# Graph attention layer 2: masked maxima of two factors on three engines, in place of step functions and bf16 parts

## The edit

Layer 2 now forms, for each pair of 128 x 1024 tiles of a head, mask times the larger of a row factor (one row per head, spread over the partitions) and a column factor, in f32. A string fixes which engines make a pair: V for VectorE alone (one operation a tile, from PSUM), G for ScalarE (ReLU of the difference, then the lift) and GpSimd (mask). There are 21 V and 11 G pairs a batch. TensorE takes the pairs in the order of the string, with f32 values of 16 columns and a denominator padded to 32. Row factors are made once for all heads, and spread to PSUM by TensorE and, for ScalarE, to SBUF by DMA. The bf16 cuts, the step tiles, the sign tiles, the reductions and the mixing are gone. In layer 3, GpSimd makes the third bf16 parts of q and k in place of VectorE, and the projection of v comes after the first two score tiles.

```diff
+MAKER1 = "VVGV" "VGVV" "GVVG" "VGVV" "GVGV" "VGVG" "VVGV" "VGVV"
+RING1 = 3
+OUT1_AT = {3: 0, 4: 1, 5: 2, 7: 3, 8: 4, 10: 5}
...
# SyncE
+                for h in range(1, H1):
+                    if h >= 5:
+                        sp.wait_ge(over1.sem, over1.at(b, 2 * made_by("G", 4 * (h - 3))))
+                    gam_in[h % 4].by(sp.dma_start(
+                        gam[:, h % 4, :], gamp[h:P:H1, :].unsqueeze(1).broadcast_to([P // H1, H1, N])), 16)
...
# GpSimd
-                split_low(H1, F1, r1, v1[:, :, :, :], 0, POOL_SPLIT)
...
-                for h in range(H1):
-                    gp.wait_ge(t_out.sem, t_out.at(b, h + 1))
...
+                vf1_ready.by(gp.tensor_tensor(vf1[:, :, :, 0:DH1], w1.rearrange("p t (h f) -> p t h f", h=H1),
+                                              vf1[:, :, :, DH1:32], ALU.mult))
+                for k, n in enumerate(GPS_AT):
+                    for odd in range(2):
+                        tile = cut1[2 * (k % RING1) + odd]
+                        gp.wait_ge(lifted1.sem, lifted1.at(b, 2 * k + odd + 1))
+                        cut1_ready.by(gp.tensor_tensor(tile, tile, mask_t[:, 2 * (n % 4) + odd, :], ALU.mult))
...
+                for u in range(2):
+                    gp.wait_ge(resid_ready.sem, resid_ready.at(b, u + 1))
+                    gp.wait_ge(mid_ready.sem, mid_ready.at(b, u + 1))
+                    parts_ready.by(gp.tensor_tensor(parts[:, u, 2, :], resid[:, u, :], parts[:, u, 1, :],
+                                                    ALU.subtract))
...
# ScalarE
-                for h in range(1, H1):
-                    rows(h, 2 * (h % 2), sbc[:, h % 2, :])
-                    signs(h, range(ACT_TILES), sbc[:, h % 2, :], H1, h)
+                capped1.by(act.activation(gamp[:, :].rearrange("p (a n) -> p a n", a=2), ps[:, 4:6, :], ACT.Relu,
+                                          bias=bias1[:, 0:1], scale=SLOPE - 1.0))
+                gam8_ready.by(act.activation(gamp[:, :], gamp[:, :], ACT.Exp, bias=bias3[:, 1:2], scale=-1.0))
...
+                for k, n in enumerate(GPS_AT):
+                    if k in OUT1_AT:
+                        out1(OUT1_AT[k])
...
+                    for odd in range(2):
+                        over1.by(act.activation(cut1[2 * (k % RING1) + odd].rearrange("p (a n) -> p a n", a=2), src,
+                                                ACT.Relu, bias=ew[:, 0, jt + odd, h:h + 1]))
+                    for odd in range(2):
+                        tile = cut1[2 * (k % RING1) + odd]
+                        act.wait_ge(over1.sem, over1.at(b, 2 * k + odd + 1))
+                        lifted1.by(act.activation(tile, tile, ACT.Identity, bias=ew[:, 1, jt + odd, h:h + 1]))
...
# VectorE
-                    for u in range(2):
-                        ve.wait_ge(resid_ready.sem, resid_ready.at(b, u + 1))
-                        ve.wait_ge(mid_ready.sem, mid_ready.at(b, u + 1))
-                        parts_ready.by(ve.tensor_tensor(parts[:, u, 2, :], resid[:, u, :], parts[:, u, 1, :],
-                                                        ALU.subtract))
...
-                split_high(H1, F1, r1, v1[:, :, :, :], 0)
-                split_rest(H1, F1, r1, v1[:, :, :, :])
...
-                for h in range(H1):
-                    ve.wait_ge(rows_out.sem, rows_out.at(b, h + 1))
-                    steps(h, h, sbc[:, h % 2, :])
-                    if h == 0:
-                        g_sums()
-                    else:
-                        t_sums(h - 1)
-                t_sums(H1 - 1)
+                def scaled1(p):
+                    ve.wait_ge(turned1.sem, turned1.at(b, 2 * p + 2))
...
+                    link(ve.tensor_tensor(rd, acc[:, :, :, :, DH1], lone, ALU.add))
+                    link(ve.reciprocal(rd, rd))
+                    for a in range(2):
+                        ins = ve.tensor_tensor(out[:, a, :, 2 * p:2 * p + 2, :], acc[:, a, :, :, 0:DH1],
+                                               rd[:, a, :, :].unsqueeze(3).broadcast_to([P, HT, 2, DH1]), ALU.mult)
+                    hn1_ready.by(ins)
+                for k, n in enumerate(VEC_AT):
+                    h = n // 4
...
+                    if k >= 10 and k % 5 == 0:
+                        scaled1(k // 5 - 2)
+                    if k >= RING1:
+                        ve.wait_ge(pv1.sem, pv1.at(b, 5 * VEC_AT[k - RING1] + 5))
+                    for odd in range(2):
+                        jt = 2 * (n % 4) + odd
+                        made1_ready.by(ve.scalar_tensor_tensor(
+                            made1[:, 2 * (k % RING1) + odd, :],
+                            ps[:, 2 * (h % 2):2 * (h % 2) + 2, :].rearrange("p a n -> p (a n)"),
+                            ew[:, 1, jt, h:h + 1], mask_t[:, jt, :], ALU.max, ALU.mult))
+                scaled1(H1 // 2 - 1)
...
# TensorE
+                def values1(n):
+                    h, g, m = n // 4, n % 4, made_by(MAKER1[n], n)
+                    if MAKER1[n] == "V":
+                        tiles = [made1[:, 2 * (m % RING1) + odd, :] for odd in range(2)]
+                        pe.wait_ge(made1_ready.sem, made1_ready.at(b, 2 * m + 2))
+                    else:
+                        tiles = [cut1[2 * (m % RING1) + odd] for odd in range(2)]
+                        pe.wait_ge(cut1_ready.sem, cut1_ready.at(b, 2 * m + 2))
...
+                    for odd in range(2):
+                        for half in range(2):
+                            c = 64 * odd + 32 * half
+                            ins = pe.matmul(ps[c:c + 32, 4 + h % 2, :], vf1[:, 2 * g + odd, h, :],
+                                            tiles[odd][:, half * HALF:(half + 1) * HALF],
+                                            start=(g == 0), stop=(g == NT // 2 - 1))
+                    pv1.by(ins, 5)
+                for n in range(len(MAKER1)):
+                    h = n // 4
+                    values1(n)
...
+                    if n % 4 == 0 and 0 < h < H1 - 1:
+                        spread1(h + 1)
+                    if n % 4 == 3 and h:
+                        turn1(h - 1)
+                turn1(H1 - 1)
...
-                v_ps.by(rows_of(hT, wqkv[:, 2 * D:3 * D], 4, D, 4))
...
-                for k in range(2 * NT + 2):
+                natural_scores(0)
+                natural_scores(1)
+                v_ps.by(rows_of(hT, wqkv[:, 2 * D:3 * D], 4, D, 4))
+                for k in range(2, 2 * NT + 2):
```

More of the change, by code:

```diff
@@ L54, in masked_late, with made_by @@
     return n % NT in ((1, 3, 4, 5, 7) if n // NT < H1 - 1 else (1, 3, 5))
+def made_by(kind, n):
+    return MAKER1[:n].count(kind)
 def gated_tiles(n):
     return sum(masked_late(k) for k in range(n))
-POOL_SPLIT = 5
 SHIFT, GTOP, QTOP = 40.0, 75.0, 110.0
-ACT_TILES = 6
+FAR = QTOP + SHIFT
+MAKER1 = "VVGV" "VGVV" "GVVG" "VGVV" "GVGV" "VGVG" "VVGV" "VGVV"
+VEC_AT = [n for n in range(len(MAKER1)) if MAKER1[n] == "V"]
+GPS_AT = [n for n in range(len(MAKER1)) if MAKER1[n] == "G"]
+RING1 = 3
+OUT1_AT = {3: 0, 4: 1, 5: 2, 7: 3, 8: 4, 10: 5}
 class Signal:
@@ L141, in program @@
         gsum = sb("gsum", [P, NT, H1, DH1 + 1])
-        csum = sb("csum", [P, H1 * (DH1 + 1)])
+        csumc = sb("csumc", [P, 1])
+        meanw = sb("meanw", [1, D])
+        csum2 = sb("csum2", [P, H1 * (DH1 + 1)])
+        wrow = sb("wrow", [P, 2, P])
+        csum3 = sb("csum3", [1, D + 1])
         stats = sb("stats", [P, NT, 6])
@@ L164, in program @@
         bias3 = sb("bias3", [P, 3])
+        cols = sb("cols", [P, 3])
+        fold = sb("fold", [P, 64])
+        bias1 = sb("bias1", [P, 1])
         ones_k = sb("ones_k", [P, 2], BF16)
@@ L187, in ctx2 @@
                 :, (h % 2) * HALF:(h % 2 + 1) * HALF]
-        sign = parts[:, :, :, :].rearrange("p a b n -> p (a b) n")[:, 0:4, :]
         F1 = DH1 + 1
         F3 = D + 1
-        kview = arena[:, 1, :].bitcast(BF16)
-        r1 = kview[:, 0:NT * H1 * 6 * F1].rearrange("p (t h s r f) -> p t h s r f", h=H1, s=2, r=3, f=F1)
+        vf1 = arena[:, 1, 0:NT * H1 * 32].rearrange("p (t h f) -> p t h f", h=H1, f=32)
+        gam = arena[:, 0, :].rearrange("p (s n) -> p s n", n=N)
+        ctx1 = arena[:, 1, NT * H1 * 32:NT * H1 * 32 + N].rearrange("p (s n) -> p s n", n=HALF)
+        made1 = maps[:, 0:2 * RING1, :]
+        spare1 = parts[:, :, :, :].rearrange("p a b n -> p (a b n)").bitcast(F32).rearrange("p (s n) -> p s n", n=N)
+        cut1 = (maps[:, 6, :], maps[:, 7, :], spare1[:, 0, :], spare1[:, 1, :], spare1[:, 2, :], flat(hn[:, :, :]))
+        gamp = gsum[:, :, :, :].rearrange("p t h f -> p (t h f)")[:, 0:N]
         vf3 = gsum[:, :, :, :].rearrange("p t h f -> p (t h f)")[:, 0:NT * F3].rearrange(
@@ L249, in program @@
         args_ready = signal("args_ready", 2)
[L250 to L255, removed]
+        weights = signal("weights", 3)
+        rows_ps = signal("rows_ps", 3)
+        bias1_ready = signal("bias1_ready", 1)
+        capped1 = signal("capped1", 1)
+        gam8_ready = signal("gam8_ready", 1)
```

(180 more changed lines are left out.)

236 lines of the change are left out of this document (53 added, 183 removed).

## The program it belongs to

```python
# layer 2 (8 heads of 16)
x_proj = einsum('bnd,hdf->bhnf', x, W)
e_src, e_dst = einsum(x_proj, a_src), einsum(x_proj, a_dst)
e = leaky_relu(e_src[..., :, None] + e_dst[..., None, :], 0.2)
e = e + softplus(beta_tilde) * log(prior + 1e-6)      # prior is the 0/1 adjacency
e = where(adj > 0, e, most_negative)
h = einsum('bhij,bhjf->bhif', softmax(e), x_proj)
return h @ W_out.T
# layer 3 (8 heads of 16): masked softmax attention over all 1024 nodes, two layer norms, an MLP
qkv = x @ w_qkv; scores = q @ k.T / 4; attn = softmax(where(adj > 0, scores, -1e9)) ...
```

## The kernel as it stood

| quantity | value |
|---|---|
| median of 3 runs | 3475.64 us (3470.94 to 3476.96) |
| profiled execution, its own time | 3476.08 us |
| span of the profile | 3474.1 us |
| TensorE busy | 2504.4 us (72%) |
| VectorE busy | 2480.2 us (71%) |
| ScalarE busy | 1688.0 us (49%) |
| GpSimd busy | 1455.1 us (42%) |
| chain that ended last | issue 37%, POOL 26%, PE 19%, DVE 11%, ACT 5% |

### Its profile

One profiled execution on the slowest core, in us unless ns is written; L12 is line 12 of the kernel. 1 busy time (PEld: TensorE's weight loads), 2 busy tenths in 40 slices (PEclk: granted clock), 3 DMA queues, 4 the chain that ended last, 5 costly groups with the idle time before them and its releaser, 6 DMA issues.

```text
span 3474.1 us, 51779 instructions
## 1 busy us (share of the span) xinstructions
PE 2504.4 (72%) x16245; PEld 1180.8 (34%) x16245; DVE 2480.2 (71%) x6878; ACT 1688.0 (49%) x1869; POOL 1455.1 (42%) x954
## 2 busy tenths in 40 slices
PE   2677966678756887569785696856967569666795
PEld 1243342422424224242242422333233332424324
DVE  4787657976578766777667785777857778577774
ACT  1463625645346454365443654535645446345462
POOL 1333723446243452435533364333634237243372
PEclk9877978879888898788897888977989779887797
DMA  2001000010000100001000010000100000000100
GB/s 74 7 1 33 6 7 7 1 37 1 7 7 1 37 1 8 7 1 37 1 8 7 4 35 1 8 7 14 24 1 8 7 21 18 1 7 1 27 11 7
DMA packets 47309, 43.12 MB, mean 12 GB/s; under 512 B 14576, under 2 KB 33648, under 8 KB 47024
## 3 DMA queue, kind: packets, MB, share of 16 engines
q1 hardware_dynamic: 43952, 36.42, 4.3%
q10 hardware_dynamic: 3072, 3.15, 0.4%
HBM read 10.03 MB, written 4.19 MB: 4 GB/s over the span
## 4 chain that ended last, share of the span: by engine, by line
issue 37%; POOL 26%; PE 19%; DVE 11%; ACT 5%; POOLq 1%; DVEq 0%; ACTq 0%
POOL maps L491 14%; PE ps L1516 4%; DVE maps L969 2%; PE ps L1240 2%; PE ps L1268 2%; PE ps L1230 2%; PE ps L1221 2%; POOL bufd L453 2%; PE ps L1332 2%; POOL rstd L423 2%; DVE maps L933 1%; POOL arena L478 1%; POOL arena L475 1%; POOL arena L479 1%; ACT parts L580 1%
## 5 line engine op out<-in xcount | busy, mean ns | idle before, releaser
L491 POOL TENSOR_TENSOR maps<-maps,mask_t 128x1024 f32<-128x1024 f32 x304 | 645.9, 2135 | 295.1 <-ACT maps L633 295.1
L633 ACT ACTIVATE maps<-ps,bias 128x1024 f32<-128x1024 f32 x512 | 561.9, 1114 | 310.1 <-PE ps L1412 192.3
L580 ACT ACTIVATE parts<-maps,sd 128x1024 bf16<-128x1024 f32 x384 | 412.1, 1138 | 211.0 <-DVE maps L933 205.0
L1060 DVE CUSTOM_DVE_ANT_0 junk<-ps,block_n,mhalf 128x512 bf16<-128x512 f32 x512 | 359.6, 747 | 71.8 <-issue 69.6
L1412 PE MATMUL ps<-arena 97*128 97x512 bf16 x1024 | 359.5, 395 | 41.6 <-ACT maps L633 41.6
L1060 DVE CUSTOM_DVE_ANT_0 junk<-ps,block_n 128x512 bf16<-128x512 f32 x512 | 334.8, 686 | 65.9 <-issue 61.7
L1379 PE MATMUL ps<-arena 96*128 96x512 bf16 x896 | 363.2, 411 | 13.3 <-DVE mhalf L1060 4.4
L969 DVE SCALAR_TENSOR_TENSOR maps<-ps,nlim_t 128x1024 f32<-128x1024 f32 x256 | 301.5, 1220 | 85.5 <-PE ps L1268 84.3
L593 ACT ACTIVATE maps<-maps 128x1024 f32<-128x1024 f32 x256 | 269.9, 1057 | 149.2 <-DVE maps L969 144.3
L1347 PE MATMUL ps<-arena,maps 128*128 128x102 bf16 x4096 | 254.1, 216 | 111.8 <-DVE maps L936 61.8
L933 DVE TENSOR_TENSOR maps<-parts,nlim_t 128x1024 bf16<-128x1024 bf16 x384 | 305.6, 854 | 15.3 <-ACT parts L580 8.8
(11 more groups left out here) (246 smaller groups left out, 4357.6 us busy)
## 6 DMA issues: line engine op xcount, KB each, us to landing
arena<-parts SPq DMA_DIRECT2D x672, 32.0 KB, 2.0
maps<-in_adj SPq DMA_DIRECT2D x1, 4096.0 KB, 12.7
xin<-in_x SPq DMA_DIRECT2D x8, 512.0 KB, 4.0
out_x<-xr SPq DMA_DIRECT2D x8, 512.0 KB, 3.2
arena<-parts ACTq DMA_DIRECT2D x96, 32.0 KB, 2.0
wqkv<-in_L_gnn_w_qkv SPq DMA_DIRECT2D x1, 192.0 KB, 4.8
ffn<-in_L_gnn_w SPq DMA_DIRECT2D x2, 64.0 KB, 3.5
bufd<-in_L_gnn_a SPq DMA_DIRECT2D x1, 128.0 KB, 3.7
```

The lines of the kernel that those rows point to most:

```text
L491: gated.by(gp.tensor_tensor(tile, tile, mask_t[:, n % NT, :], ALU.mult))
L580: sign_ready.by(act.activation(sign[:, k % 4, :], src, ACT.Sign, bias=sd[:, jt, nh + h:nh + h + 1]))
L633: p2_ready.by(act.activation(maps[:, n % 8, :].rearrange("p (a n) -> p a n", a=2), ps[:, 2 * (n % 2):2 * (n % 2) + 2, :], ACT.Sigmoid, bia ...
L1060: nat_used.by(ve.tensor_tensor_reduce(junk[:, k % 3, :], ps[:, 6 + k % 2, :], block_n[:, it, half * HALF:(half + 1) * HALF], -1.0, half_mi ...
```

## Forecast, written ahead of the run

VectorE was to pace layer 2's tiles: 63 us, plus 9 head and 8 tail, make 80 in place of 106.6, gaining 26.6; with layer 3's 2.5, 29 a batch, 233 over eight, hence 3240 us (3185 to 3320).

## On the chip

The edit saved 8.3% of the run time.

The kernel takes 3185.47 us (median of 4 runs, 3180.99 to 3186.48) in place of 3473.31 us beside it: 288 us less, ratio 0.9168 (95% interval 0.9152 to 0.9184). The profiled execution took 3180.99 us, with a span of 3179.1 us.

A forecast was written before the change was run, and what follows sets the result against it.

The forecast's parts named there:

- the term for layer 3: Layer 3, ahead of the row maxima: 2.49 us of VectorE's work leave its path, counted as 2.5 us a batch.
- What bounded layer 2, and its beginning: Layer 2's first 23.8 us cut bf16 parts on the way to batch end; new head estimated 9 us past old first copy.
- VectorE sets the pace of the tile making: Layer 2's tile stage: VectorE's 56 us of work is the longest stream; losses between streams make it 63 us.
- The tail of layer 2: End of layer 2, up to the residual: estimated at 8 us.
- GpSimd at 2.1 us a tile beside VectorE: Layer 2's tile making: GpSimd masks 22 tiles at 2.135 us each, 47 us.
- The way to a slower kernel: Layer 2: rings serialise the 11 ScalarE and GpSimd pairs, 94 us, stage 111, kernel about 3510 us; slower given 0.03.

## Looking back

### Why the direction was right and the gain too small

The prediction was 3240 us (3185 to 3320), a gain of 233 us: 26.6 us a batch in layer 2 and 2.5 us in layer 3. Measured were 3185 us, at the very edge of the range, and 288 us. The main cause was named rightly: layer 2 lost its long beginning (16.7 us a batch) and shared its tile making among three engines (14.8 us a batch from the first tile to the first sum with the residual). With layer 2 changed alone the kernel gained 230 us, where the prediction had 213 for it. The step that failed is the term for layer 3: 20 us forecast, 60 measured, because it counted VectorE's time alone and nothing for TensorE's wait and clock.

- **What bounded layer 2, and its beginning: right, but for one reading.** The prediction put the cutting into bf16 parts and GpSimd's mixing on the way to the end of the batch. Without them the first tile starts 14.2 us behind the last norm coefficient in place of 30.9, a gain of 16.7 us a batch. The prediction had allowed 16.2 us (9 us past VectorE's old first copy, which stood 7.2 us behind that coefficient), 2 us too many. It read all of the old first 23.8 us as cutting; weighting and cutting the values, from the first to the last of these rows of the kernel before, takes 13.9 us of them, and the rest is copies, maxima, factors and waits:

```profile
1032.70 2.32 DVE L906 TENSOR_TENSOR arena<-v,ew 128x1088 f32<-128x1088 f32 x1
...
1046.02 0.58 DVE L921 TENSOR_TENSOR arena<-arena 128x408 bf16<-128x408 f32 x1
```

- **VectorE sets the pace of the tile making: right.** It was given 56 us of work and, with losses between the streams, 63 us. From the first tile to the last the stage takes 59.7 us, in which VectorE is busy for 53.1 and waits 6.3 us (0.23, 2.14 and 3.93 us) for TensorE, which in turn waits for GpSimd's tiles (3.19 us ahead of the longest). So the losses came nearly as assumed, and it was the work that was put 3 us too high. With all 64 tiles on VectorE the same stretch took 79.7 us with VectorE busy 79.2, and the kernel 3388 us. So the new formula on VectorE alone, together with the layer 3 part, gives only 87 of the 288 us; most of the rest comes from the 22 tiles that ScalarE and GpSimd make (20 us a batch) and from the tail of the layer, which then runs at a better clock (4.8 us a batch).
- **The tail of layer 2, estimated at 8 us from the last tile to the first sum with the residual: met, in part by luck.** It took 8.3 us at a granted clock of 0.87. With the layer 3 part left out, the same matmuls took 11.5 us at 0.58 in most batches, and the prediction had no term for the clock.
- **GpSimd at 2.1 us a tile beside VectorE: right.** It took 2.14 us for a masked tile with VectorE busy beside it, and 4.2 us for the two third parts that VectorE made in 2.5 us. The Trainium skill (GPSIMD Engine Reference, Engine selection) calls GpSimd about twice as slow as VectorE for two-input elementwise work; the trace agrees in order, 1.7 times here. It was worth giving it the work all the same, since it stood idle.
- **The layer 3 term: wrong, 20 us forecast and 60 measured.** The prediction took VectorE's 2.5 us a batch off its path when GpSimd makes the third bf16 parts, and counted nothing else. With layer 2 changed and the layer 3 part left out the kernel took 3245 us, with it 3185; on the old layer 2 the same part was worth 27 us. VectorE's own share is about 2.3 us a batch, 18 us in all. What the prediction left out is that TensorE waits while VectorE makes the parts. The row stood in the trace of the kernel before, and the wait is short after the change:

```profile
1150.06 1.22 PE L1382 MATMUL ps<-parts 16*128 16x512 bf16 x2 [3.07 <-DVE mhalf L1060]
```

```profile
1040.67 0.38 PE L1414 MATMUL ps<-parts 16*128 16x512 bf16 x1 [0.58 <-DVE mhalf L1043]
```

Behind the wait of 3.07 us TensorE ran near its lower clock, at 0.52 of full speed through the 22 us that follow, with layer 2 changed and the layer 3 part left out; without the wait the clock there was about 0.77 in five batches of the kernel after and 0.64 in three. Later stages of unchanged code went along, the tail of layer 2 among them.

- **That the wait costs, and not VectorE's time alone, was tried directly.** Three unused matmuls put into that wait, with the parts still on VectorE, made the kernel faster, from 3245 to 3222 us. So 23.5 of the 60 us came back with nothing taken from VectorE. In the stretch behind the wait the clock was 0.52 without the filling, and with it about 0.60 in four batches and 0.75 in four. The Trainium skill (TensorE: Matmul & The Clock Gate, Part 1) says that "the default state is throttled, and activity releases the throttle"; these runs agree.
- **The way to a slower kernel** (the tile buffers make the pairs of ScalarE and GpSimd run one behind another, 111 us for the stage) did not come: ScalarE, GpSimd and VectorE were busy 49.9, 48.8 and 53.1 us in the same 59.7 us.

What stays open: how a wait in layer 3 reaches stages 100 us later is not shown. With layer 2 changed alone the wait of 3.07 us stands in all eight batches, yet layer 2 of the second batch, behind it, still has the short tail of 8.4 us. Nor do these runs explain why each stage comes at just one of two or three lengths, batch after batch (385.7 us in five of the after batches, 389.1 in two). The masked tiles of layer 3 take 106.1 us at a mean clock of 1.00 or 107.5 to 107.8 us at 0.98 to 0.99; that this too is the clock is likely and was not tried. The filling gave back 23.5 of the 60 us, and some 18 us are VectorE's parts. The rest fits the clock and was not separated: a batch of 392.5 us with the filling is 1.7 us longer in the masked tiles and 3.3 us in layer 4 and layer 1 than one of 385.7 in the kernel after, and in the first 14 us of layer 4 the clock is 0.87 there (first row) and 1.00 in the kernel after (second row):

```profile
444.00:458.00 14.00, 12.27 (x68) 9.42 (x66) 10.96 (x10) 5.47 (x7) 0.00 (x0) 0.87 0.00 1
```

```profile
826.10:840.10 14.00, 12.35 (x83) 9.50 (x82) 12.37 (x11) 5.45 (x7) 0.00 (x0) 1.00 0.00 1
```

### What to carry to other kernels

When a stage is bound by making elementwise tiles, count its tiles per engine first: here 22 of 64 tiles moved to two half-idle engines were worth 20 us a batch, though the second of them needs 2.1 us a tile. Price a small saving on another engine also by the wait it takes from TensorE: moving 2.5 us of VectorE's work, and with it a 3 us wait of TensorE, gave 7.5 us a batch, and filling that wait with useless matmuls alone gave 2.9. Where unchanged stretches change length in a trace, look at the granted clock of those stretches before looking for a new wait.

### What the hardware showed unexpectedly

The kernel became faster when TensorE was given more to do: three unused 512-column matmuls a batch, put into a wait of 3.07 us, took 23.5 us off 3245. Also, most stages keep their length to within about 0.1 us over many batches and differ by 1.5 to 3 us in others, with the same instructions: the whole of layer 2 was 82.3 us in two batches and about 85.3 in six when layer 2 was changed alone, its tail at a granted clock of 0.57 to 0.59 where it was long.
